# Inverse standard deviations by a power on Pool, biases in the weighing, tanh gates and norm tiles on ScalarE

### Which function is being tuned?

```python
x = x + L0_conv(_ln_c(x))      # 7x7 neighbourhood attention, 8 heads of 16, eps 1e-6
t = t + L0_ffn(_ln_t(t))       # 8 experts, 128 -> 256 -> 128, relu, eps 1e-5
x = x + L1_conv(_ln_c(x))      # complex scan along rows and columns, gates, norm of 256 features
t = t + L1_ffn(_ln_t(t))       # 8 experts, 128 -> 512 -> 128, gelu

def _ln_t(v, eps=1e-05):
    return (v - mean(v)) / jnp.sqrt(var(v) + eps)

# L0_ffn: weights of the two largest logits; L1_ffn: softmax over all 8, then the two largest
h = relu(einsum('td,edf->etf', xf, w1) + b1[:, None, :])
y = einsum('etf,efd->etd', h, w2) + b2[:, None, :]
out = einsum('etd,te->td', y, combine)

# end of L1_conv
feat = (feat - mu) * rsqrt(var + 1e-05) * ln_g + ln_b
return feat * gate @ Wo + bo
```

### Which lines change?

Inverse deviations are a sum and a power of -0.5 on Pool, in all four norms and for the features. Of the four normed tiles of a norm (but the first) two are made by ScalarE. The second biases come in as a scalar of the weighing. Exp of the gates becomes Tanh with e^x = (1 + tanh(x/2)) / (1 - tanh(x/2)) on VectorE. The high parts of the weight units 6 to 11 are made by casting DMAs that Pool issues. The gate sigmoid's scaling goes from ScalarE to Pool. The combine weights are turned later, the denominators of attention come ahead of its value products, the feature transposes ahead of the projection; filler products (`keep_warm`) stand between the transposes of a norm.

```diff
+                def inverse_std(use, tiles, eps, done):          # Pool
+                    var, out, own = mean_var[:, tiles, 1], rstd[:, tiles], std[:, use, tiles]
+                    link(nc.gpsimd.tensor_scalar(own, var, eps, None, ALU.add))
+                    nc.gpsimd.tensor_tensor(out, own, minus_half[:, tiles], ALU.pow).then_inc(done, 1)
+                def inverse_rows(k, eps):
+                    for half in range(2):
+                        pool.wait_ge(var_ready, 2 * k + half + 1)
+                        two = slice(2 * half, 2 * half + 2)
+                        inverse_std(k, two, eps, rstd_ready)
...
+                for u in range(CAST_FROM, UNITS):                # CAST_FROM = 6
+                    nc.gpsimd.dma_start(w_hi[:, u, :], ffn1_w[:, 1024 * (u - 4):1024 * (u - 3)]).then_inc(ld_cast[u - CAST_FROM], 16)
...
+                pool.wait_ge(lam_act, 1)
+                nc.gpsimd.tensor_scalar(abw(LAM_SCAN)[:, :, 1:, :], awb(LAM_T)[:, :, 1:, :], 0.5, 0.5,
+                                        ALU.mult, ALU.add).then_inc(lam_ready, 1)
...
-                def std_dev(k, eps_col):                         # ScalarE
-                    for half in range(2):
-                        act.wait_ge(var_ready, 2 * k + half + 1)
-                        two = slice(2 * half, 2 * half + 2)
-                        nc.scalar.activation(std[:, two], mean_var[:, two, 1], ACT.Sqrt,
-                                             bias=col[:, eps_col:eps_col + 1]).then_inc(std_ready, 1)
+                def norm_rows(k):
+                    act.wait_ge(mean_scaled, k)
+                    for n in (2, 3):
+                        nc.scalar.activation(x_norm[:, n, :], x_tok[:, n, :], ACT.Identity, bias=minus_mean[:, n:n + 1],
+                                             scale=rstd[:, n:n + 1]).then_inc(norm_act, 1)
...
-                load_table(ACT.Sqrt)
+                load_table(ACT.Silu)
...
-                        nc.scalar.activation(gate_e[:, :, :], gate_e[:, :, :], ACT.Exp).then_inc(f["exp_out"], 1)
-                    gate_exp()
+                        nc.scalar.activation(gate_e[:, :, :], gate_e[:, :, :], ACT.Tanh, scale=0.5).then_inc(f["exp_out"], 1)
                     for n in range(EXPERTS * chunks):
+                        if n == 1:
+                            gate_exp()
...
-                for u in range(6, UNITS):
-                    split_high(u)
-                act.wait_ge(feat_var, 1)
-                nc.scalar.activation(std[:, :], mean_var[:, :, 1], ACT.Sqrt,
-                                     bias=col[:, COL_EPS5:COL_EPS5 + 1]).then_inc(feat_std, 1)
-                std_dev(3, COL_EPS5)
+                load_table(ACT.Gelu)
+                norm_rows(3)
                 high_rows(3)
-                load_table(ACT.Exp)
                 mixture(1, ACT.Gelu)
...
                     for half in range(2):                        # VectorE, layer_norm
-                        dve.wait_ge(std_ready, 2 * k + half + 1)
+                        dve.wait_ge(rstd_ready, 2 * k + half + 1)
                         two = slice(2 * half, 2 * half + 2)
-                        link(nc.vector.reciprocal(rstd[:, two], std[:, two]))
-                        for n in (2 * half, 2 * half + 1):
+                        if k >= 1 and half == 1:
+                            nc.vector.scalar_tensor_tensor(minus_mean[:, two], mean_var[:, two, 0], -1.0, rstd[:, two],
+                                                           ALU.mult, ALU.mult).then_inc(mean_scaled, 1)
+                        own = (2 * half, 2 * half + 1) if k == 0 else (half,)
+                        for n in own:
...
-                        nc.vector.tensor_tensor(place, ps[:, 4 + s, own], weight_b[:, s, own],
-                                                ALU.mult).then_inc(f["y_weighted"], 1)
+                        bias = col[:, COL_B2[k] + e:COL_B2[k] + e + 1]
+                        nc.vector.scalar_tensor_tensor(place, ps[:, 4 + s, own], bias, weight_b[:, s, own],
+                                                       ALU.add, ALU.mult).then_inc(f["y_weighted"], 1)
...
                         nc.tensor.transpose(ps[:, 7 - n // 2, tile(n % 2)], x_norm[:, n, :], ident[:, :]).then_inc(xt_in_psum, 1)
+                        if k >= 1:
+                            keep_warm((1, 0, 1, 3)[n], bank)
...
                     hidden(H_AHEAD)                              # TensorE, mixture
-                    turn_combine()
                     expert_out(0)
-                    if k == 1:
-                        pe.wait_ge(f["comb_t_ready"], 1)
-                        for n in range(TILES):
-                            for part in (b2_hi, b2_lo):
-                                last = nc.tensor.matmul(ps[:, 5, tile(n)], comb_t[:, tile(n)], part[:, C:], start=(n == 0 and part is b2_hi),
-                                                        stop=(part is b2_lo), skip_group_check=True)
-                        last.then_inc(f["b2_in_psum"], 1)
                     for n in range(H_AHEAD + 1, EXPERTS * chunks):
                         hidden(n)
+                        if n == H_AHEAD + 1 + k:
+                            turn_combine()
                         expert_out(n - H_AHEAD)
```

More of the change, by code:

```diff
@@ L68 @@
 UNITS = 12
+CAST_FROM = 6
 QUADRANT = 32
@@ L75 @@
 COL_EPS6, COL_EPS5, COL_BV = 66, 67, 68
-COLS = 69
+COL_B2 = (69, 77)
+COLS = 85
 ROW_BPROJ, ROW_BO, ROW_BGATE, ROW_IOTA, ROWS = 0, 128, 256, 272, 280
@@ L110, in attention_tables, with build @@
     return halves.view(np.float32)
-def build(nc, x, attn_w, cols, rows, identity, mask_table, small_w, b2_rows, ffn0_w, conv_w, ffn1_w, out):
+def build(nc, x, attn_w, cols, rows, identity, mask_table, small_w, ffn0_w, conv_w, ffn1_w, out):
     with ExitStack() as ctx:
@@ L148, in build @@
         mean_var = sb("mean_var", [P, TILES, 2])
-        std = sb("std", [P, TILES])
+        std = sb("std", [P, 5, TILES])
+        minus_half = sb("minus_half", [P, TILES])
         rstd = sb("rstd", [P, TILES])
@@ L184, in build @@
         ld_w = [sem(f"ld_w{u}") for u in range(12)]
+        ld_cast = [sem(f"ld_cast{u}") for u in range(CAST_FROM, 12)]
         stored = sem("stored")
@@ L208, in build @@
         ffn = [{n: sem(f"ffn{k}_{n}") for n in (
-            "logits_in_psum", "exp_in", "exp_out", "comb_ready", "comb_t_in_psum", "comb_t_ready",
-            "b2_in_psum", "b2_added", "h_in_psum", "h_ready", "h_whole", "chunk_out", "lo_ready", "y_weighted", "weight_ready", "acc_step", "out_in_psum")} for k in range(2)]
+            "logits_in_psum", "exp_in", "exp_out", "comb_ready", "comb_t_in_psum", "h_in_psum", "h_ready", "h_whole", "chunk_out", "lo_ready", "y_weighted", "weight_ready", "acc_step", "out_in_psum")} for k in range(2)]
         trig_in, trig_ready, rot_ready = sem("trig_in"), sem("trig_ready"), sem("rot_ready")
@@ L341, in split_low @@
                 def split_low(u):
-                    pool.wait_ge(w_hi_ready, u + 1)
+                    if u < CAST_FROM:
+                        pool.wait_ge(w_hi_ready, u + 1)
+                    else:
+                        pool.wait_ge(ld_w[u], 16)
+                        pool.wait_ge(ld_cast[u - CAST_FROM], 16)
                     nc.gpsimd.tensor_tensor(w_lo[:, u, :], w_raw[:, u, :],
                                             w_hi[:, u, :].bitcast(F32), ALU.subtract).then_inc(w_lo_ready, 1)
-                pool.wait_ge(split_hi, 2)
+                pool.wait_ge(split_hi, 1)
                 nc.gpsimd.tensor_tensor(gate_w[:, :, 1, :], gate_raw, gate_w[:, :, 0, :].bitcast(F32), ALU.subtract)
-                nc.gpsimd.tensor_tensor(b2_lo[:, :], b2_raw[:, :], b2_hi[:, :].bitcast(F32), ALU.subtract)
                 for u in range(4):
                     split_low(u)
-                pool.wait_ge(split_hi, 3)
+                pool.wait_ge(split_hi, 2)
                 nc.gpsimd.tensor_tensor(conv_lo[:, :], conv_raw[:, 0:640], conv_hi[:, :].bitcast(F32),
                                         ALU.subtract).then_inc(split_lo, 1)
+                inverse_rows(1, 1e-5)
                 def accumulate(k, some):
@@ L363, in accumulate @@
                             nc.gpsimd.tensor_copy(acc[:, :], term[:, 0, :]).then_inc(f["acc_step"], 1)
+                        elif e == EXPERTS - 2:
+                            pool.wait_ge(f["acc_step"], e)
+                            for own in (pair(0), pair(1)):
+                                nc.gpsimd.tensor_tensor(acc[:, own], acc[:, own], term[:, 0, own], ALU.add).then_inc(f["acc_step"], 1)
                         else:
@@ L373, in _ @@
                 accumulate(0, (3, 4, 5, 6))
+                inverse_rows(2, 1e-6)
                 pool.wait_ge(residual_ready, 2 * TILES)
-                pool.wait_ge(norm_ready, 3 * TILES)
+                pool.wait_ge(norm_ready, 2 * TILES)
+                pool.wait_ge(norm_act, 4)
                 nc.gpsimd.tensor_tensor(
@@ L396, in _ @@
```

(123 more changed lines are left out.)

63 lines of the change are left out of this document (22 added, 41 removed).

### Where does the old version spend its time?

One profiled execution on the slowest core, in us unless ns is written; L12 is line 12 of the kernel. 1 busy time (PEld: TensorE's weight loads), 2 busy tenths in 40 slices (PEclk: granted clock), 3 DMA queues, 4 the chain that ended last, 5 costly groups with the idle time before them and its releaser, 6 DMA issues. The chain is left out here.

```text
span 151.8 us, 2312 instructions
## 1 busy us (share of the span) xinstructions
PE 134.1 (88%) x775; PEld 105.1 (69%) x775; DVE 111.6 (74%) x311; ACT 113.1 (74%) x194; POOL 61.4 (40%) x50
## 2 busy tenths in 40 slices
PE   6999888998999999974915989997999999999992
PEld 4457467876788888753802988684888888888871
DVE  1664967878679999958499578869795785696572
ACT  3398567895699988603899597379998898889800
POOL 7202960492023866332157600005999632133030
PEclk9999999999879999998697899999999999999999
DMA  4999993000000000000000000000000000000002
GB/s 93 231 340 375 419 413 150 4 4 0 0 0 4 0 0 0 0 0 2 0 0 0 4 0 0 0 0 0 4 0 0 0 4 2 4 0 0 0 0 69
DMA packets 3738, 8.07 MB, mean 53 GB/s; under 512 B 618, under 2 KB 1914, under 8 KB 3726
## 3 DMA queue, kind: packets, MB, share of 16 engines
q1 hardware_dynamic: 3726, 7.92, 14.9%
HBM read 7.65 MB, written 0.26 MB: 52 GB/s over the span
## 5 line engine op out<-in xcount | busy, mean ns | idle before, releaser
L344 POOL TENSOR_TENSOR w_lo<-w_raw,w_hi 128x1024 fp32r<-128x1024 f32 x12 | 28.4, 2387 | 35.3 <-DVE comb_parts L735 27.9
L511 ACT ACTIVATE h_hi<-ps,col 128x512 fp32r<-128x512 f32 x48 | 33.7, 702 | 4.2
L743 DVE TENSOR_TENSOR h_lo<-ps,h_hi 128x512 fp32r<-128x512 f32 x48 | 30.9, 679 | 2.3 <-ACT ps L512 2.3
L512 ACT ACTIVATE ps<-ps,col 128x512 f32<-128x512 f32 x48 | 32.1, 669 | 0.0
L366 POOL TENSOR_TENSOR acc<-acc,term 128x512 f32<-128x512 f32 x12 | 15.5, 1292 | 24.6 <-DVE term L759 24.3
L1058 PE MATMUL ps<-x_hi,w_hi 128*128 128x512 f32 x48 | 19.8, 412 | 0.0
L1062 PE MATMUL ps<-x_lo,w_hi 128*128 128x512 f32 x48 | 19.6, 408 | 0.0
L1059 PE MATMUL ps<-x_hi,w_lo 128*128 128x512 f32 x48 | 19.4, 404 | 0.0
L868 PE MATMUL ps<-h_hi,w_hi 128*128 128x512 f32 x48 | 19.1, 398 | 0.0
L872 PE MATMUL ps<-h_lo,w_hi 128*128 128x512 f32 x48 | 18.8, 392 | 0.2 <-DVE h_lo L743 0.2
L869 PE MATMUL ps<-h_hi,w_lo 128*128 128x512 f32 x48 | 18.9, 395 | 0.0
(11 more groups left out here) (204 smaller groups left out, 251.4 us busy)
## 6 DMA issues: line engine op xcount, KB each, us to landing
w_raw<-in_ffn_w SPq DMA_DIRECT2D x12, 512.0 KB, 10.3
conv_raw<-in_conv_w SPq DMA_DIRECT2D x1, 448.0 KB, 8.9
attn_raw<-in_attn_w SPq DMA_DIRECT2D x1, 320.0 KB, 3.7
x_tok<-in_x SPq DMA_DIRECT2D x1, 256.0 KB, 2.9
out<-x_tok SPq DMA_DIRECT2D x2, 128.0 KB, 1.9
row<-in_rows SPq DMA_DIRECT2D x1, 140.0 KB, 3.2
ident<-in_identity SPq DMA_DIRECT2D x1, 64.0 KB, 3.5
probs<-in_mask_table SPq DMA_DIRECT2D x1, 45.0 KB
```

The source lines that it names most:

```text
L344: nc.gpsimd.tensor_tensor(w_lo[:, u, :], w_raw[:, u, :], w_hi[:, u, :].bitcast(F32), ALU.subtract).then_inc(w_lo_ready, 1)
L511: nc.scalar.activation(h_hi[:, n % H_SLOTS, :], bank, func, bias=bias).then_inc(f["h_ready"], 1)
L512: nc.scalar.activation(bank, bank, func, bias=bias).then_inc(f["h_whole"], 1)
L743: nc.vector.tensor_tensor(h_lo[:, n % H_SLOTS, :], ps[:, H_BANKS[n % H_RING], :], h_hi[:, n % H_SLOTS, :].bitcast(F32), ALU.subtract).then ...
```

### How fast was the old version?

| | |
|---|---|
| median of 3 runs | 155.54 us (153.59 to 157.27) |
| the profiled execution's own time | 153.66 us |
| its span | 151.8 us |
| PE busy | 134.1 us, 88% of the span |
| ScalarE (ACT) busy | 113.1 us, 74% |
| VectorE (DVE) busy | 111.6 us, 74% |
| Pool busy | 61.4 us, 40% |
| table loads of ScalarE | 7, 9.0 us in all |
| mean granted clock of TensorE | 0.966 of full speed |

### Did it help?

Run time went up by 3.9%.

| | before | changed |
|---|---|---|
| median | 156.18 us (4 runs, 153.59 to 157.27) | 160.98 us (4 runs, 159.75 to 162.59) |
| profiled execution, its span | 153.66 us, 151.8 us | 160.77 us, 159.0 us |
| mean granted clock | 0.966 | 0.945 |

The changed kernel is slower: ratio 1.0389, 95% interval 1.0196 to 1.0582. The interval excludes no change, but its lower end lies just under 2%. The ratio compares the fast runs alone, three of the changed kernel (160.57 us on average) and two of the one before (154.57), so it is larger than that of the two medians, 1.031. The profiled execution of before was its fastest, so the two spans stand 7.2 us apart where the medians stand 4.8.

A forecast was written before the change was run, and what follows sets the result against it. TensorE was taken to bound the kernel, at 88% of the span. Terms 0.8 + 1.7 + 3.1 + 0.5 + 0.5 - 1.2 = 5.4 us, from 155.5 to 150.1; forecast 150.3 us, between 146.5 and 154.5.

The forecast's parts named there:

- the charge for the norms: Three norms: one more VectorE operation before ScalarE, the second tile waiting too; a loss of 0.4 us each, 1.2 us.
- End of attention: Before the last scaling: multiplying both denominators first lets the 1.76 us reciprocal run beside the value products; gain 0.8 us.
- The strongest rival named: Power on Pool takes some 2 us per call, casting loads delay Pool before the first mixture; about 160 us; slower 0.07.
- Mixtures: Mixture 1's start loses its 0.98 us combine-weight wait and 1.1 us bias products, mixture 0 eight such products; gain 3.1 us.
- Features: Statistics' 1.08 us wait for transposes and VectorE's 0.63 us idle from a table load go; together 1.7 us gain.
- Warmer clock: Filler products between the transposes keep the clock warmer; gain 0.5 us, a guess.
- Start of the kernel: At the kernel's start, no square root table is loaded; gain 0.5 us.

### Why was the prediction wrong?

It said 150.3 us, 5.2 us under the 155.5 it started from; by its median the kernel became 4.8 us slower (160.98 against 156.18 us).

**The main cause was not in the sum.** Pool's low part of weight unit 6, a 128x1024 subtraction of 2.34 us, was placed right behind the last norm's power. VectorE's next 128x2 multiplication, the one that hands ScalarE its biases, began 0.06 us after it and ended 0.02 us after it: 2.30 us instead of 0.16. TensorE stood 2.73 us and then worked at the lower of its two clock levels (granted clock 0.50) from 104 to 110.8 us. With this one operation moved behind the combine weights the kernel took 156.03 us, level with the kernel before (156.44 us beside it). With filler products laid over the stall and nothing moved, it took 157.98 us. So about 2 us were the stall and about 3 us the clock after it. The step that failed is the charge for the norms: 0.4 us for each, for one more step through VectorE, without asking what Pool would do beside that step. For the last norm it was 3.0 us, and the clock behind it cost about 3 us more. The prediction counted the powers and the casting loads as Pool's new work and left out the subtraction that the change moves beside that step.

That a small operation of VectorE, begun just after Pool's, ends only with it is shown here, in five kernels. Why is not shown by a run. The Trainium skill, "SBUF — State Buffer", section "Who interferes with whom", states a reason: "A DVE instruction with two SBUF inputs contends with a GpSimd instruction that reads SBUF". It calls the shared ports an exclusive lock and says that the order of issue decides who blocks. The trace agrees: means and inverse deviations both lie in SBUF, and at 112.7 us VectorE's low parts, with one input in PSUM, took 1.94 us for three, their usual time, beside the same kind of operation on Pool.

**End of attention: 0.8 us of gain forecast, 1.8 us lost.** The step was "with both denominators multiplied first it runs beside the value products". It does, but before it already did so for all but 0.6 us. And the new order moved the first image's value products, projection and residual behind the last exponentials. From the end of these to the last variances it took 7.0 us against 5.1; with the old order put back alone it was 5.1 again, and the kernel took 158.34 us against 160.98. How much of that reaches the end is less sure: with that subtraction moved, the mask products ahead of the first transposes and the old order too, the ratio to the kernel before was the same 0.998 as with the subtraction moved alone.

**Norms: right in mechanism, off in size.** 1.2 us were charged for three. The two that had no collision cost 0.8 and 0.7 us more, and with the subtraction moved away the last one 0.9. The power takes 0.73 us and not the 0.3 that was taken from a small subtraction of 0.23 us. With a product in its place the second norm took 2.50 us instead of 3.01. The strongest rival named, a power of 2 us, had the right time (160 us) by luck, for a wrong reason.

**Mixtures: 3.1 us forecast, about half came.** Mixture 1, with the subtraction moved, took 51.6 us from its last high part to the end against 53.1 before: 1.45 us, from the wait for the combine weights and the bias products, both gone, for which 2.1 were taken. Mixture 0 gained nothing (30.7 us both times). The eight bias products are gone, but TensorE waits 1.1 us for the combine weights, whose gates now take more steps on VectorE, it waits 1.0 us instead of 0.6 for Pool's last sum, and each weighing with a bias takes 0.75 us where it took 0.68. Eight products of that mixture at the lower clock before looked like a further gain. They ended at 43.8 us, the combine weights were there at 44.4 and TensorE came to them at 44.9, so by an estimate from these marks the slow products had cost no more than 0.5 us.

**Features: the table load's share came, the transposes' did not.** 1.7 us were forecast, 0.63 of it for the table load: from variances to the first residual it now takes 1.53 us instead of 2.00, 0.47 less. The transposes no longer wait behind their own projection, but now behind the 32 products of the gates, which began 3.9 us later than before (87.14 and 83.23 us) and ran partly at the lower clock. The statistics stand idle 1.28 us, not 1.08. In the timeline of the changed kernel, PE's first line is the last 16 of those products:

```profile
90.45 1.95 PE L1165 MATMUL ps<-conv_raw,weight_b 128*128 128x128 f32 x16
...
92.24 1.04 PE L1186 MATMUL ps<-ident,h_full 128*128 128x128 f32 x8
...
93.32 1.43 DVE L866 BATCH_NORM_STATS2 bn<-ps 128x6 f32<-128x256 f32 x4 [1.28 <-PE ps L1186]
...
96.69 0.60 DVE L881 SCALAR_TENSOR_TENSOR x_tok<-x_norm,rstd,ps 128x128 f32<-128x128 f32 x2 [0.37 <-POOL rstd L327]
```

In their place the scans, not in the sum, became 1.5 us shorter from the last high part to the last feature: ScalarE starts on them 0.9 us after that part, not 1.4, without a table load, and Pool takes over the two scalings of the sigmoid.

**Warmer clock: 0.5 us guessed, the opposite came on the whole.** At two places with fillers ahead it is warmer, though no run takes these fillers away: the first products of 512 columns in mixture 0 and in the scans' projections begin 0.23 us apart, where eight and three of them ran at the lower level before. But the first projections of attention, the end of the scans (for longer than before) and the start of mixture 1 were at the lower level, and the mean granted clock went from 0.966 to 0.945.

**Start of the kernel: 0.5 us forecast, nothing came.** The high parts ended at 8.06 us (8.21 before), and the first projections then ran partly at the lower clock level, so that the first scores came at 13.1 us and not at 11.7. With the mask products put back ahead of the transposes, alone, they came at 14.4 us. All seven traces of the changed kernel and its variants have such a stretch; the one of the kernel before has none, but it is of one of the two shortest of 24 executions (153.59 and 153.70 us, the others 155.1 to 157.3). So whether the change brings the stretch, and why it comes, stays open.

With three placements undone (the subtraction, the end of attention, the mask products behind the first transposes) and every new operation kept, the kernel took 154.82 us against 155.44 beside it, ratio 0.998 (0.995 to 1.001): the change without these three placements is about even.

### What carries over to other kernels?

When an operation is moved on Pool, look at what VectorE does beside it in the 2 us that follow: a long subtraction on Pool belongs where VectorE has nothing short and urgent with both inputs in SBUF. Where a wait comes ahead of a long stretch of products, price it twice, once as the wait and once as the clock after it. A table load or a bias product that is taken away is worth only what waited for it: in mixture 0 and in the features here the next wait stood right behind.

### What did the runs show of the hardware?

- A 128x2 multiplication of VectorE took 0.16 us, and 2.29 to 2.36 us in all five kernels in which Pool's 128x1024 subtraction had begun 0.06 to 0.08 us earlier (the changed one, and those with filler, attention's old order, a product for the power and the masks first). In the two kernels with the subtraction moved it took 0.16 us.
- A power of 128x2 on Pool took 0.73 us, of 128x4 1.03 us; a product in its place 0.20 us.
- After 2.73 us without work TensorE's products began 0.43 us apart for some 5 us, and after 1.83 us in the kernel with a product for the power too; with 15 filler products and a wait of 0.38 us in the same place they kept 0.23 us. The clock did not fall in the gap: it was granted 1.00 for another 1 us after work had begun again at 102.98 us, then 0.50. The Trainium skill, "TensorE: Matmul & The Clock Gate", Part 1, says that activity releases the throttle; the trace agrees in so far as fillers that compute nothing useful kept the granted clock at 1.00.
- The granted clock of the records can miss a slow stretch. In three executions (attention in its old order, a product for the power, the masks first) it stood at 1.00 from the start of the trace while products of 512 columns began 0.43 us apart up to 13.3 to 13.9 us; the distance of starts is the surer sign.
- Six casting loads of 512 KB from Pool's queue took Pool 0.6 us each to issue and kept the DMA engines busy to about 32 us instead of 25; no wait of TensorE in either trace was for a weight unit. No run took these loads back, so what else they cost is not shown.
